# A gated scan on TensorE: the order of the parts of a state product

## The edit

Chunk 0 now takes full tiles with the high parts, full tiles with the low parts, column tiles, row tiles. Chunk 1 takes row tiles, column tiles, high parts, low parts. Before it writes its first bank, chunk 1 waits until VectorE has read all three banks of its step before (`banks_read`); in the old order the wait for the high parts stood for that. The matmuls themselves are the same.

```diff
--- before.py
+++ after.py
@@ -1510,32 +1510,61 @@
                 bank_free(i, "turn", c, j)
                 turn(2 * i + 1 if c else 2 * i + 2, c, j)
 
-            def state_product(c, h, l, whole, high_in, low_in, midway=None):
+            def state_product(c, h, l, whole, high_in, low_in, banks_read, midway=None):
+
+
 
 
                 bank = [ps[:, 3 * c + j, :] for j in range(3)]
                 cols = [W00["A"], W00["A"], A11]
-                for j in TILES:
-                    high_in(j)
-                    for ww in (wh, wl):
-                        pe.matmul(bank[j], ww[:, cols[j]], h[:, j, :], start=(ww is wh), stop=False, skip_group_check=True)
-                if midway:
-                    midway()
-                for j in range(2):
-                    pe.matmul(bank[2][C1 * j:C1 * (j + 1)], sh.a01[:, :], whole[:, j, :],
-                              start=False, stop=False, skip_group_check=True)
-                for j in TILES:
-                    low_in(j)
-                    mm = pe.matmul(bank[j], wh[:, cols[j]], l[:, j, :], start=False, stop=(j == 2), skip_group_check=True)
-                    if j == 2:
-                        mm.then_inc(Q[c]["mm"], 1)
-                for ww, x in ((wh, h), (wl, h), (wh, l)):
+                done = Q[c]["mm"]
+
+                def highs(first):
+                    for j in TILES:
+                        high_in(j)
+                        for ww in (wh, wl):
+                            pe.matmul(bank[j], ww[:, cols[j]], h[:, j, :], start=(first and ww is wh), stop=False,
+                                      skip_group_check=True)
+
+                def lows(last):
+                    for j in TILES:
+                        low_in(j)
+                        mm = pe.matmul(bank[j], wh[:, cols[j]], l[:, j, :], start=False, stop=last, skip_group_check=True)
+                        if last:
+                            mm.then_inc(done, 1)
+
+                def column_tiles(first):
                     for j in range(2):
-                        rows = slice(C1 * j, C1 * (j + 1))
-                        mm = pe.matmul(bank[j], ww[rows, W10["A"]], x[rows, 2, :], start=False, stop=(x is l),
-                                       skip_group_check=True)
-                        if x is l:
-                            mm.then_inc(Q[c]["mm"], 1)
+                        mm = pe.matmul(bank[2][C1 * j:C1 * (j + 1)], sh.a01[:, :], whole[:, j, :],
+                                       start=first, stop=not first, skip_group_check=True)
+                    if not first:
+                        mm.then_inc(done, 1)
+
+                def row_tiles(first):
+                    for ww, x in ((wh, h), (wl, h), (wh, l)):
+                        for j in range(2):
+                            rows = slice(C1 * j, C1 * (j + 1))
+                            mm = pe.matmul(bank[j], ww[rows, W10["A"]], x[rows, 2, :], start=(first and x is h and ww is wh),
+                                           stop=(not first and x is l), skip_group_check=True)
+                            if x is l and not first:
+                                mm.then_inc(done, 1)
+
+                if c == 0:
+                    highs(True)
+                    lows(False)
+                    column_tiles(False)
+                    row_tiles(False)
+                else:
+                    banks_read()
+                    high_in(2)
+                    low_in(2)
+                    row_tiles(True)
+                    if midway:
+                        midway()
+                    high_in(1)
+                    column_tiles(True)
+                    highs(False)
+                    lows(True)
 
             def product(c, w, h, l, high_in, low_in, midway=None, third_free=None):
 
@@ -1625,11 +1654,17 @@
                 def high_in(j):
                     pe.wait_ge(q["h_hi"], HL * i + 3 * (s - 1) + place[j])
 
+                def banks_read():
+                    if s - 1 in SUMMED:
+                        pe.wait_ge(q["mult"], 9 * i + 3 * SUMMED.index(s - 1) + place[TILES[-1]])
+                    else:
+                        pe.wait_ge(q["h_done"], HL * i + 3 * (s - 2) + place[TILES[-1]])
+
                 midway = (lambda: last_back(0)) if last else None
                 if s == 1:
                     product(c, "A", hi[c], lo[c], high_in, low_in, midway)
                 else:
-                    state_product(c, hi[c], lo[c], value(c, s - 1), high_in, low_in, midway)
+                    state_product(c, hi[c], lo[c], value(c, s - 1), high_in, low_in, banks_read, midway)
 
             def last_back(c):
                 for k in range(GT):
```

## The computation

```python
xn = _ln(x, norm1_scale, norm1_bias)
u = jnp.einsum('bhwc,cd->bhwd', xn, Wu) + bu
g = jax.nn.sigmoid(jnp.einsum('bhwc,cd->bhwd', xn, Wg) + bg)

def step(h, _):
    h = g * jnp.einsum('bhwc,cd->bhwd', h, A) + (1.0 - g) * u
    return (h, None)
h_last, _ = jax.lax.scan(step, jnp.zeros_like(u), None, length=T)   # T = 8
x = x + h_last
...
```

## The kernel as it stood

| what | value |
|---|---|
| time, median of 3 | 1142.91 us (1142.13 to 1143.01) |
| profiled execution: its time, its span | 1143.59 us, 1142.0 us |
| the whole span: TensorE, VectorE, ScalarE, GpSimd busy | 92%, 72%, 63%, 30% |
| mean granted TensorE clock | 0.964 |
| VectorE, one bank times the gate (L1374) | 680 ns, x168 |
| ScalarE, one high part (L1317) | 629 ns, x144 |
| GpSimd, one low part (L1241) | 1501 ns, x96 |
| TensorE, both column tiles of a product (L1525) | 1.08 us |

### Its profile

The page is one execution under the profiler, slowest core; times in us unless marked ns, Lnnn a source line. Parts: engine busy times, 40 slices in busy tenths (PEclk is TensorE's granted clock), DMA queues, the critical chain, the costliest instruction groups (busy, mean ns, idle before and its releaser), DMA issues. The chain is left out here.

```text
span 1142.0 us, 25847 instructions
## 1 busy us (share of the span) xinstructions
PE 1052.0 (92%) x9224; PEld 809.8 (71%) x9224; DVE 824.8 (72%) x2102; ACT 719.8 (63%) x1325; POOL 345.6 (30%) x365
## 2 busy tenths in 40 slices
PE   4579999986899999997999999999998799999998
PEld 2278888872788888886655655655644588999997
DVE  7565555635788788887697699699699676666665
ACT  4556566646666777665765765765643467666665
POOL 2060112112322222222266176275267011111110
PEclk9888999998899999998999999999998799999999
DMA  9688899957600000001000000000000010111111
GB/s 293 218 176 166 162 182 191 163 125 160 132 1 0 0 0 0 0 0 49 1 1 1 1 1 1 1 1 1 1 1 1 1 28 21 24 25 28 28 28 41
DMA packets 141385, 64.22 MB, mean 56 GB/s; under 512 B 116992, under 2 KB 136096, under 8 KB 141296
## 3 DMA queue, kind: packets, MB, share of 16 engines
q1 hardware_dynamic: 134344, 38.31, 17.6%
q0 software_dynamic: 4096, 11.39, 3.8%
q10 hardware_dynamic: 2864, 13.40, 3.2%
HBM read 44.21 MB, written 12.58 MB: 50 GB/s over the span
## 5 line engine op out<-in xcount | busy, mean ns | idle before, releaser
L1126 PE MATMUL L_conv_ps<-w2hl,L_conv_hhi 128*128 128x384 f32 x768 | 225.7, 362 | 0.0
L934 ACT ACTIVATE L_conv_hf<-L_conv_ps,L_conv_b 128x512 f32<-128x512 f32 x192 | 132.1, 688 | 140.5 <-PE L_conv_ps L1107 139.6
L1126 PE MATMUL L_conv_ps<-w2hl,L_conv_hlo 128*128 128x192 f32 x768 | 187.9, 251 | 0.0
L888 POOL TENSOR_TENSOR X<-X,L_conv_b 128x192 f32 (+1 forms) x128 | 74.6, 614 | 363.9 <-DVE L_conv_hlo L1008 333.0
L1241 POOL TENSOR_TENSOR sc_lo<-XS,sc_hi 128x512 fp32r<-128x512 f32 x96 | 142.6, 1501 | 114.1 <-ACT sc_hi L1317 114.1
L1008 DVE TENSOR_TENSOR L_conv_hlo<-L_conv_hf,L_conv_hhi 128x512 fp32r<-128x512 f32 x192 | 130.2, 692 | 59.1 <-ACT L_conv_hhi L943 58.2
L1126 PEld LDWEIGHTS L_conv_ps<-w2hl,L_conv_hlo 128*128 128x128 f32 x768 | 146.2, 191 | 0.1
L1126 PEld LDWEIGHTS L_conv_ps<-w2hl,L_conv_hhi 128*128 128x128 f32 x768 | 144.4, 188 | 0.1
L1317 ACT ACTIVATE sc_hi<-XS 128x512 fp32r<-128x512 f32 x144 | 87.6, 629 | 81.9 <-DVE XS L1382 27.6
L655 PE MATMUL psF<-spectrum,X 100*24 100x64 f32 x4352 | 128.0, 290 | 8.3 <-issue 4.4
L655 PEld LDWEIGHTS psF<-spectrum,X 100*24 100x24 f32 x4352 | 121.3, 121 | 17.4 <-issue 17.0
(11 more groups left out here) (153 smaller groups left out, 2134.6 us busy)
## 6 DMA issues: line engine op xcount, KB each, us to landing
X<-in_L_conv_w SPq DMA_DIRECT2D x136, 144.0 KB
rows_spectrum<-XS ACTq DMA_DIRECT2D x8, 768.0 KB, 4.7
d<-rows_spectrum ACTq DMA_DIRECT2D x8, 768.0 KB, 4.7
X<-in_x SPq DMA_DIRECT2D x32, 192.0 KB, 4.8
out<-X SPq DMA_DIRECT2D x60, 96.0 KB, 2.3
XS<-d POOLq DMA_DIRECT2D x48, 96.0 KB, 4.5
XS<-in_x POOLq DMA_DIRECT2D x4, 768.0 KB, 9.2
X<-in_x POOLq DMA_DIRECT2D x4, 768.0 KB, 15.7
```

What stands on the lines that cost most here:

```text
L888: nc.gpsimd.tensor_tensor(X[:, GT * i + k, :], X[:, GT * i + k, :], b2[:, :], ALU.add).then_inc(biased if XS is None else based, 1)
L934: nc.scalar.activation(hf[:, m % 3, :], ps[:, RB + m % 2, :], gelu, bias=b1[:, m:m + 1]).then_inc(act1, 1)
L1126: mm = pe.matmul(o, x, w, start=(m == 0 and n == 0), stop=(m == MT - 1 and n == 1), skip_group_check=True)
```

## A guess before measuring

TensorE was taken to bound the scan, with VectorE close behind. Removing 84 changes of tile shape at 0.2 us saves 17 us, less 5 us for new waits: 12 us saved, predicted 1131 us, range 1126 to 1138.

## Measured

Change in run time: -0.46%.

| | kernel before | changed kernel |
|---|---|---|
| median of 20 runs each, us | 1144.87 (1141.39 to 1148.85) | 1139.53 (1137.65 to 1143.14) |
| ratio, 95% interval | | 0.9954 (0.9944 to 0.9963) |
| profiled execution: its span | 1142.0 | 1139.0 |
| scan in it: first product of step 2 to the next layer's first matmul | 571.80 to 895.31 = 323.5 | 574.76 to 892.53 = 317.8 |
| scan without its end: first product of step 2 to the start of step 7 in the last pair | 571.80 to 870.81 = 299.01 | 574.76 to 867.79 = 293.03 |

The change made the kernel 5.3 us faster; 12 us were forecast, with 1138 us as the upper end of the range. The stretch of the scan is the cleaner measure of what follows, because it leaves out what runs ahead of it (in the profiled executions told of here it begins anywhere between 570 and 578 us). It is 5.7 us shorter.

The account below looks back on a forecast made before the run.

Parts of the forecast that it names:

- The price and the count: TensorE in the scan: a change of tile shape costs about 0.2 us; 84 fewer changes save 17 us on the path.
- the first step: Scan: TensorE bounds it, busy 19.69 and 20.00 of 20 us, with VectorE close behind at 19.4 us.
- the term for new waits: Scan: 5 us taken off the saving, as third banks finish later and chunk 0's low parts are needed about 1 us sooner.
- VectorE's limit: Steps 2 to 5: VectorE works 38.8 of 40 us, so a pair can gain about 2 us against 2.4 wanted.
- The rival of the forecast: 48 products: waits for GpSimd and later third banks cost half a microsecond each, 24 us against 17; about 1150 us; slower 0.07.

## Looking back

### Why the gain was half of what was forecast

The changed kernel takes 0.9954 of the time before (0.9944 to 0.9963), 5.3 us less of 1145; the forecast was 12 us less, from 17 us of removed changes of tile shape minus 5 us for new waits.

The price and the count held. A change between full, column and row tiles was estimated at 0.2 us; where nothing else interferes, a step of both chunks fell from 8.80 to 7.94 us, 0.215 us for each of the four changes taken away. That makes 84 x 0.215 = 18 us over the scan. The Trainium skill, page "TensorEngine Tiling (Array Packing)", section Key Properties, says that changing the tiling mode drains TensorE; the trace agrees in so far as each change cost 0.215 us here; that it is a drain no trace shows.

What failed is the first step, that TensorE bounds the scan, and with it the term for new waits, 5 us where 12 were lost (18 less 6). TensorE showed 19.69 and 20.00 busy us of 20 and hardly a wait, but VectorE, 19.4 us busy, was the engine that set the pace from the first step of a pair on, until it caught up (in step 5 of the second pair). It has a second operation on every tile in steps 1 and 3 (the addition), and falls behind there. In both kernels it runs without a pause from step 3 to step 5 of the second pair, and the same stretch of its work took 18.98 us before and 18.97 after. GpSimd's work in steps 4 and 5 passes that test as well (11.39 and 11.40 us without a pause), so it takes the runs that lift work off either engine to tell them apart. The old order's changes of shape only filled the time in which TensorE would have waited, so it seemed the limit.

The runs put numbers on it, for the scan from step 2 of the first pair to step 7 of the last. With the new order in steps 6 and 7 alone it was 5.6 us shorter; in steps 2 to 5 alone, 0.4 us; the full change, 6.0. With step 3's addition left out of both kernels the new order was worth 13.2 us instead of 6.0. With the additions of steps 1 and 3 left out, the changed kernel's scan fell by 14.8 us, and every wait ahead of a state product was gone, those for GpSimd too, whose work was untouched. So the main cause of the shortfall is VectorE's additions in steps 1 and 3.

The forecast had set VectorE's limit too softly: it let a pair gain about 2 us in steps 2 to 5, from VectorE's 1.2 us of idle time and the slack between the chunks. These steps gained nothing in the first three pairs; they became 0.26, 0.52 and 0.54 us longer, and only the last pair won 1.1 us. In the first pair VectorE has no statistics to take, and still its work from step 1 to step 4 took as long after the change as before (29.07 and 29.05 us): up to there the two additions suffice. In step 5 of that pair VectorE does wait for TensorE, and TensorE for GpSimd; the line is of the changed kernel:

```profile
611.94 1.89 DVE L1374 TENSOR_TENSOR XS<-sc_ps,XS 128x512 f32<-128x512 f32 x3 [2.18 <-PE sc_ps L1532]
```

The rival of the forecast, new waits for GpSimd's low parts, is there as well: step 5 of the first three pairs grew from 8.8 to 9.6 us, since the low parts are wanted earlier and GpSimd, behind a late VectorE, has three extra low parts of the next chunk to make. With those three cut to 32 columns the scan was 5.0 us shorter than after the change, all of it in steps 4 and 5 of these pairs; but step 3's addition left out frees the same steps. There the two causes act together, and neither delays TensorE in those steps without the other. Of the 14.8 us that the changed kernel loses to both additions, 6.0 lie in those steps; 8.8 lie in steps 2 and 3 and in step 4 of the last pair, which the relief of GpSimd left as they were within 0.06 us, and are VectorE's alone.

The end of the scan settles nothing. In the last product chunk 1's row tiles now run ahead of the transposes of chunk 0's result, and the rest behind them, partly at a granted clock of 0.50 (1.2 GHz). From the start of step 7 to the end the last pair took 24.74 us instead of 24.50; but with the new order in steps 6 and 7 alone it took 23.36, and the kernel before without step 3's addition 22.35. So a loss there by the new order is not shown.

### What to carry to other kernels

An engine that is 100% busy and hardly waits need not set the pace: if a second engine is over 95% busy in the same stretch, ask which of the two would have idled without the other, step by step and not as an average. To see it afterwards, take the same stretch of the second engine's work in both traces; if it has no pause and keeps its length to a hundredth, the saving on the first is lost there, and that engine is a candidate for what sets the pace. It is no proof: here two engines passed in the same steps, and only leaving out work of each told what was whose. A saving is then worth having only in the steps in which the second engine waits: the new order in steps 6 and 7 alone gained 5.6 us of the 6.0 us that it gained in all steps.

### What the runs showed of the hardware that was not expected

VectorE's operations are not of one length. Its low part (L1389), which reads two tensors in SBUF, took 0.68 to 1.79 us at one size; a bank times the gate, which reads PSUM and SBUF, kept to 0.67 to 0.69. The groups of the changed kernel (count: min/median/max ns, first and last start):

```profile
L1389 DVE TENSOR_TENSOR sc_lo<-XS,sc_hi x48: 678/1278/1786, 574.5 to 869.8; 128x512 fp32r<-128x512 f32 x48
```

```profile
L1374 DVE TENSOR_TENSOR XS<-sc_ps,XS x168: 666/678/693, 570.2 to 886.7; 128x512 f32<-128x512 f32 x168
```

One low part that began while GpSimd was idle, and one inside GpSimd's unbroken stretch shown above:

```profile
681.93 0.68 DVE L1389 TENSOR_TENSOR sc_lo<-XS,sc_hi 128x512 fp32r<-128x512 f32 x1
...
688.34 1.79 DVE L1389 TENSOR_TENSOR sc_lo<-XS,sc_hi 128x512 fp32r<-128x512 f32 x1
```

The Trainium skill, page "SBUF — State Buffer", section "Who interferes with whom", says that a VectorE instruction with two inputs in SBUF contends with a GpSimd instruction that reads SBUF, and one with a single SBUF input does not (outside certain modes); these lengths agree: of the 48, the 16 that took 0.68 us met no GpSimd operation, and the 32 that took 0.84 us or more ran beside one. So part of VectorE's full load is GpSimd's doing. How much of it sets the pace was not tried by itself; with GpSimd's three extra operations cut to 32 columns, VectorE's stretch of 18.97 us took 18.71.
